# Attention's product with V: which operand is stationary, and where the result lies

## The diff under test

The exponentials become stationary (64 queries at a time, 128 rows of two heads' keys) and V with its ones columns moves, 18 columns wide, 9 for each head. The results of the two batch elements of a pair lie in the two halves of the partitions, queries on partitions. Two banks, one for each half of the heads, take the place of one bank and of `bankB`. The copy to `U` and the transposes back are gone; VectorE divides from the bank, in one multiplication for each half. The transpose of the maxima moves from the start of TensorE's step to behind the first two scores and into `bankA`; the last transposes go to `bankC`.

```diff
-    VC = 32
+    HC = DH + 1
+    VC = 2 * HC
+    HALF = NP * 4 * VC
...
-        O_ps = bank("O")
+        O_ps = [bank("O0"), bank("O1")]
         A_ps = bank("bankA")
-        B_ps = bank("bankB")
...
-            def unnormalised(g, half, prev):
-                act.wait_ge(pv_done[4 * half + 3], g + 1)
-                if prev:
-                    act.wait_ge(ut_done[half], g)
-                nc.scalar.activation(U[:, half, :], O_ps[:, :], ACT.Copy).then_inc(u_ready[half], 1)
...
                 def divide(half):
 
-                    src = (A_ps, B_ps)[half][:, :].rearrange("p (n c) -> p n c", c=VC)
-                    dve.wait_ge(ut_done[half], t - 1)
-                    nc.vector.reciprocal(rden[:, half], src[:, :, R:R + 2]).then_inc(rden_ready[half], 1)
+                    src = O_ps[half][:, 0:HALF].rearrange("p (x c) -> p x c", c=HC)
+                    dve.wait_ge(pv_done[4 * half + 3], t - 1)
+                    nc.vector.reciprocal(rden[:, half].unsqueeze(2), src[:, :, DH:HC]).then_inc(rden_ready[half], 1)
                     dve.wait_ge(rden_ready[half], t - 1)
                     if since(t, 3):
                         dve.wait_ge(ot_done, t - 2)
-                    for h in range(2):
-                        ins = nc.vector.tensor_tensor(
-                            ON[:, :, half, :, h, :],
-                            src[:, :, h * DH:(h + 1) * DH].rearrange("p (n j) d -> p n j d", n=NP),
-                            rden[:, half, :, h].rearrange("p (n j) -> p n j", n=NP).unsqueeze(3)
-                                .to_broadcast([P, NP, 4, DH]), ALU.mult)
-                    ins.then_inc(on_ready[half], 1)
+                    nc.vector.tensor_tensor(
+                        ON[:, :, half].rearrange("p n (x d) -> p n x d", d=DH),
+                        src[:, :, 0:DH].rearrange("p (n x) d -> p n x d", n=NP),
+                        rden[:, half].rearrange("p (n x) -> p n x", n=NP).unsqueeze(3)
+                            .to_broadcast([P, NP, 8, DH]),
+                        ALU.mult).then_inc(on_ready[half], 1)
...
             def values(g, ring, j, prev):
 
+                half = j // 4
                 pe.wait_ge(exp_done[j], g + 1)
-                if j == 4:
-                    pe.wait_ge(u_ready[0], g + 1)
-                elif prev and j == 0:
-                    pe.wait_ge(u_ready[1], g)
-                r = 32 * (j % 4)
-                for b in range(GB):
-                    ins = nc.tensor.matmul(O_ps[r:r + VC, b * L:(b + 1) * L], VB[ring][:, b, j, :],
-                                           E[:, j % 2, b * L:(b + 1) * L], start=True, stop=True)
+                if prev and j % 4 == 0:
+                    pe.wait_ge(on_ready[half], g)
+                for n in range(NP):
+                    at = (n * 4 + j % 4) * VC
+                    for b in range(2):
+                        ins = nc.tensor.matmul(O_ps[half][64 * b:64 * b + 64, at:at + VC],
+                                               E[:, j % 2, (2 * n + b) * L:(2 * n + b + 1) * L],
+                                               VB[ring][:, 2 * n + b, j, :], start=True, stop=True)
                 ins.then_inc(pv_done[j], 1)
...
-                def outputs_back(half):
-                    pe.wait_ge(u_ready[half], t - 1)
-                    for n in range(NP):
-                        ins = nc.tensor.transpose((A_ps, B_ps)[half][:, n * P:(n + 1) * P],
-                                                  U[:, half, n * P:(n + 1) * P], ident[:, :])
-                    ins.then_inc(ut_done[half], 1)
...
                 scores_of_slot(0)
                 scores_of_slot(1)
+                if early:
+                    pe.wait_ge(nmax_lo, t)
+                    if since(t, 3):
+                        pe.wait_ge(yp_copied, t - 2)
+                    else:
+                        pe.wait_ge(v_ready, t + 1)
+                    nc.tensor.transpose(A_ps[:, 0:P // 2].bitcast(bf16),
+                                        nmax_b[:, :, :].rearrange("p a c -> p (a c)"),
+                                        ident_b[:, :]).then_inc(mT_done, 1)
                 values_of_slot(0)
...
                 if late:
                     pe.wait_ge(on_ready[0], t - 1)
                     pe.wait_ge(on_ready[1], t - 1)
+                    if prep:
+                        pe.wait_ge(k_ready, t + 2)
+                    elif since(t, 3):
+                        pe.wait_ge(ot_ready, t - 2)
                     for n in range(NP):
-                        ins = nc.tensor.transpose(B_ps[:, n * P:(n + 1) * P],
-                                                  ON[:, n].rearrange("p a j h d -> p (a j h d)"), ident[:, :])
+                        ins = nc.tensor.transpose(C_ps[:, n * P:(n + 1) * P], ON[:, n].rearrange("p a c -> p (a c)"), ident[:, :])
                     ins.then_inc(ot_done, 1)
```

More of the change, by code:

```diff
@@ L150, in cross_attention_kernel @@
         E = sb("E", [P, 2, COLS])
-        U = sb("U", [P, 2, COLS])
-        rden = sb("rden", [P, 2, NP * 4, 2])
-        ON = sb("ON", [P, NP, 2, 4, 2, DH])
+        rden = sb("rden", [P, 2, NP * 8])
+        ON = sb("ON", [P, NP, 2, 4 * R])
         OT = sb("OT", [P, COLS])
@@ L212, in cross_attention_kernel @@
         pv_done = [sem(f"pv_done{j}") for j in range(HP)]
-        u_ready = [sem("u_ready0"), sem("u_ready1")]
-        ut_done = [sem("ut_done0"), sem("ut_done1")]
         rden_ready = [sem("rden_ready0"), sem("rden_ready1")]
@@ L474, in v_operand @@
                         ins = nc.scalar.activation(
-                            v_dst[64 * h2:64 * h2 + 64, :, b, :, h2 * DH:(h2 + 1) * DH],
+                            v_dst[64 * h2:64 * h2 + 64, :, b, :, h2 * HC:h2 * HC + DH],
                             v_src[64 * b:64 * b + 64, :, :, h2, :], ACT.Copy)
@@ L491, in step @@
                         act.wait_ge(m_in, 16 * (t - 1))
-                    nc.scalar.activation(nmaxT[:, :], B_ps[:, 0:P // 2].bitcast(bf16),
+                    nc.scalar.activation(nmaxT[:, :], A_ps[:, 0:P // 2].bitcast(bf16),
                                          ACT.Copy).then_inc(mT_ready, 1)
@@ L500, in step @@
                 exp_of_slot(3)
-                if late:
-                    unnormalised(t - 2, 1, since(t, 3))
                 if prep:
@@ L528, in step @@
                 exp_of_slot(7)
-                if early:
-                    unnormalised(t - 1, 0, late)
                 if late:
@@ L611, in _ @@
             dve.wait_ge(ada_done, 1)
-            a4 = B_ps[:, :].rearrange("p (a b) -> p a b", a=4)
+            a4 = C_ps[:, :].rearrange("p (a b) -> p a b", a=4)
             nc.vector.tensor_copy(ada[:, 1:4:2, :], a4[:, 1:4:2, :])
@@ L623, in _ @@
             for v in VB:
-                nc.vector.memset(v[0:64, :, :, R:R + 1], 1.0)
-                ins = nc.vector.memset(v[64:128, :, :, R + 1:R + 2], 1.0)
+                nc.vector.memset(v[0:64, :, :, DH:HC], 1.0)
+                ins = nc.vector.memset(v[64:128, :, :, HC + DH:VC], 1.0)
             ins.then_inc(vb_ready, 1)
@@ L710, in step @@
                 maximum_of_slot(2)
-                maximum_of_slot(3)
                 if late:
                     divide(0)
+                maximum_of_slot(3)
                 if prep:
                     spread(1, mid_ready)
+                maximum_of_slot(4)
                 if late:
                     divide(1)
-                maximum_of_slot(4)
                 maximum_of_slot(5)
@@ L726, in step @@
                         dve.wait_ge(yp_done, t - 2)
-                    nc.vector.tensor_tensor(by_batch(OT[:, :]), by_batch(B_ps[:, :]),
+                    nc.vector.tensor_tensor(by_batch(OT[:, :]), by_batch(C_ps[:, :]),
                                             per_batch(fb[:, 2, :], t - 2), ALU.add).then_inc(ot_ready, 1)
@@ L758, in _ @@
             for a in range(4):
-                dst = B_ps[:, a * B:(a + 1) * B]
+                dst = C_ps[:, a * B:(a + 1) * B]
                 cols = slice(a % 2 * H, (a % 2 + 1) * H)
@@ L876, in step @@
                     pe.wait_ge(xT_ready, t + 2)
-                    if since(t, 3):
-                        pe.wait_ge(yp_copied, t - 2)
+                    if early:
+                        pe.wait_ge(mT_ready, t)
                     elif maxima:
@@ L889, in step @@
                 maxima_of_slot(3)
[L890 to L895, removed]
-                maxima_of_slot(4)
[L897 to L902, removed]
+                maxima_of_slot(4)
                 values_of_slot(4)
@@ L905, in step @@
                 if prep:
[L906 to L909, removed]
+                    pe.wait_ge(q_ready, t + 2)
                     for n in range(NP):
@@ L930, in step @@
                     pe.wait_ge(cn_ready, t + 3)
-                    if prep:
+                    if late:
+                        pe.wait_ge(ot_ready, t - 1)
+                    elif prep:
                         pe.wait_ge(k_ready, t + 2)
```

(4 more changed lines are left out.)

## The computation

```python
xq = _ada_ln(x_q, t_vec, Wss_q, bss_q)
xkv = _ada_ln(x_kv, t_vec, Wss_kv, bss_kv)
q = (xq @ Wq + bq).reshape(B, Lq, nh, dh)
kv = (xkv @ Wkv + bkv).reshape(B, Lkv, 2, nh, dh)
k = kv[:, :, 0]
v = kv[:, :, 1]
scores = jnp.einsum('bqhd,bkhd->bhqk', q, k) / jnp.sqrt(jnp.float32(dh))
attn = jax.nn.softmax(scores, axis=-1)
out = jnp.einsum('bhqk,bkhd->bqhd', attn, v).reshape(B, Lq, H)
return x_q + (out @ Wp + bp)
```

## Baseline

| | before |
|---|---|
| time, median of 3 runs (lowest to highest) | 410.91 us (409.75 to 413.15) |
| the profiled execution's own time | 409.02 us |
| its span | 407.2 us |
| TensorE matmul busy | 356.6 us (88%) |
| TensorE weight load busy | 278.1 us (68%) |
| VectorE busy | 252.7 us (62%) |
| ScalarE busy | 213.5 us (52%) |
| GpSimd busy | 166.3 us (41%) |
| granted TensorE clock, mean | 0.987 |

### Its profile

How to read it: one execution, slowest core, us unless ns; L and a number is a source line. 1 busy time by engine, 2 the same in 40 slices (tenths; PEclk the granted TensorE clock), 3 DMA queues, 4 the chain that set the end, 5 groups by cost and what they waited for, 6 DMA issues and landing times.

```text
span 407.2 us, 12459 instructions
## 1 busy us (share of the span) xinstructions
PE 356.6 (88%) x4781; PEld 278.1 (68%) x4781; DVE 252.7 (62%) x773; ACT 213.5 (52%) x450; POOL 166.3 (41%) x334
## 2 busy tenths in 40 slices
PE   4762848879999999799999899999999999999993
PEld 2431434758686868678787768686868777788892
DVE  8264665647768686577777756767676765755112
ACT  1333243737484757457474736565665657553541
POOL 8244443443535445272626235453626262420111
PEclk9999999999999999899999989999999999999998
DMA  4219191929291929366674919394767654550100
GB/s 123 64 39 245 46 241 33 248 59 236 61 252 42 255 60 227 90 146 142 146 171 119 198 32 233 82 215 101 186 130 175 140 135 114 137 139 11 31 28 28
DMA packets 56367, 52.52 MB, mean 129 GB/s; under 512 B 6164, under 2 KB 43928, under 8 KB 56312
## 3 DMA queue, kind: packets, MB, share of 16 engines
q1 hardware_dynamic: 56312, 51.73, 54.0%
HBM read 9.05 MB, written 4.19 MB: 33 GB/s over the span
## 4 chain that ended last, share of the span: by engine, by line
PE 73%; SPq 7%; DMA 6%; DVE 6%; issue 6%; POOLq 0%; POOL 0%; ACT 0%; DVEq 0%
PE O L795 29%; PE S L809 11%; PE T L782 9%; PE bankC L873 5%; PE bankA L881 5%; DMA QS<-parts 4%; PE bankA L911 3%; SPq L302 3%; SPq L310 2%; PE bankC L842 2%; PE bankB L848 2%; PE bankB L921 2%; PE bankA L848 2%; DVE cT L634 2%; DVE bstat L547 1%
## 5 line engine op out<-in xcount | busy, mean ns | idle before, releaser
L795 PE MATMUL O<-E,VB 128*32 128x64 f32 x2048 | 138.8, 222 | 0.0
L662 DVE TENSOR_REDUCE nmax<-S 128x8 f32<-128x512 f32 x128 | 87.9, 689 | 76.7 <-PE S L809 74.5
L795 PEld LDWEIGHTS O<-E,VB 128*32 128x32 f32 x2048 | 118.6, 111 | 18.8 <-issue 12.5
L446 ACT ACTIVATE E<-T 128x512 f32<-128x512 f32 x128 | 76.0, 594 | 90.4 <-PE T L782 75.0
L415 POOL TENSOR_TENSOR Y<-YP,XB 128x512 f32<-128x512 f32 x16 | 20.3, 1268 | 134.6 <-ACT YP L535 134.6
L809 PE MATMUL S<-KS,QS 96*64 96x128 bf16 x1024 | 56.3, 233 | 11.9 <-DMA QS<-parts 10.4
L809 PEld LDWEIGHTS S<-KS,QS 96*64 96x64 bf16 x1024 | 35.5, 114 | 40.3 <-issue 32.3
L782 PE MATMUL T<-QS,KS 100*128 100x64 bf16 x1024 | 49.7, 196 | 0.6 <-DMA QS<-nmaxT 0.6
L461 ACT ACTIVATE parts<-qk 128x512 bf16<-128x512 f32 x32 | 20.0, 626 | 56.0 <-DVE qk L643 56.0
L382 POOL TENSOR_TENSOR qk_res<-qk,parts 128x512 f32<-128x512 f32 x32 | 36.9, 1155 | 30.5 <-ACT parts L461 30.4
L782 PEld LDWEIGHTS T<-QS,KS 100*128 100x128 bf16 x1024 | 38.0, 99 | 9.6 <-DMA QS<-nmaxT 0.8
(11 more groups left out here) (90 smaller groups left out, 412.8 us busy)
## 6 DMA issues: line engine op xcount, KB each, us to landing
KS<-kspread SPq DMA_DIRECT2D x96, 256.0 KB, 4.6
QS<-parts SPq DMA_DIRECT2D x96, 128.0 KB, 4.7
C<-in_ctx_dram SPq DMA_DIRECT2D x16, 256.0 KB, 5.0
X<-in_x_dram SPq DMA_DIRECT2D x16, 256.0 KB, 4.3
out_dram<-Y SPq DMA_DIRECT2D x16, 256.0 KB, 2.5
QS<-nmaxT SPq DMA_DIRECT2D x16, 32.0 KB
KS<-head_ones SPq DMA_DIRECT2D x12, 16.0 KB
wss<-in_L_xcond_Wss_q_dram SPq DMA_DIRECT2D x1, 128.0 KB
```

The source lines that it names most:

```text
L446: nc.scalar.activation(E[:, j % 2, :], T_ps[j % 2][:, :], ACT.Exp, scale=SCALE).then_inc(exp_done[j], 1)
L662: nc.vector.tensor_reduce(nmax[:, :, j, :].rearrange("p h n -> p n h"), S_ps[j % 2][:, :].rearrange("p (n h k) -> p n h k", n=NP, h=2), AX ...
L795: ins = nc.tensor.matmul(O_ps[r:r + VC, b * L:(b + 1) * L], VB[ring][:, b, j, :], E[:, j % 2, b * L:(b + 1) * L], start=True, stop=True)
```

## Forecast, written ahead of the run

TensorE was taken as the bound; 1.18 us of transposes and 1.4 us of value passes gave 2.6 us a step, 41 us over 16 steps; less 6 us, 35 us off 410.91 us: 376 us, range 354 to 400 us.

## On the chip

Slower: a run takes 2.8% more time than it did.

The changed kernel takes 424.59 us (median of 5 executions, 421.94 to 428.31) against 410.91 us before: a ratio of 1.0279, 95% interval 1.0233 to 1.0325, so it is slower by 2.8%. The profiled execution took 424.59 us, with a span of 422.8 us. The clocks in the table are those of the profiled executions; over all runs on record the kernel before had 0.934 to 0.987 and the changed kernel 0.707 to 0.777.

What follows compares the result with a forecast made beforehand.

Steps and rivals of the forecast that it cites:

- TensorE bounds the kernel where the change acts: Product with V: said to be 29% of the chain of waits, with eight slots' value passes holding 8.1 us a step.
- The transposes back, 1.18 us a step, leave TensorE's path: End of the product with V: two groups of back transposes at 0.59 us each are removed, 1.18 us a step.
- A value pass goes from 63 to about 52 ns: Product with V: loading 64 stationary float32 columns sets the pace, saving 11 ns on each of 128 passes, 1.4 us a step.
- the 2.6 us of the forecast: TensorE's step: the removed transposes and the quicker value passes together, 41 us over 16 steps.
- Part will not arrive: Score matmuls' 10.4 us wait for operand DMAs is met earlier; first and last steps are latency-bound: 6 us off the gain.
- The strongest way to the other side: Value passes: load does not overlap moving, 78 ns a pass, 0.74 us a step more, 423 us; slower by over 1%: 0.09.

## Review

### Why the prediction was wrong

The forecast was 376 us (354 to 400), with 83% for faster; the kernel took 424.59 us and is slower by 2.8%. **The main cause is TensorE's clock: its mean fell from 0.987 to 0.742 in the profiled executions, so that the same 295 matmuls of a step that are busy for 15.50 us at the full clock took 25.20 us in a step with a mean of 0.57.** Steps now vary from about 16 to 29 us, where they took 21 to 24 us before. That the clock costs the time, and not the new layout or its waits alone, is shown by moving 64 columns in each value product instead of 18, with the stationary operand, banks, waits and order kept: the clock rose to 0.862 and the time fell from 424.59 to 398.75 us, although nothing was taken off TensorE and more was moved.

Point by point:

- *TensorE bounds the kernel where the change acts.* Right for the kernel before. It stopped being true once the step was short: with the clock held up, by 64 moving columns and earlier input loads, a step takes 17.4 us with 15.5 us of TensorE in it, and the DMAs that bring the operands of the scores set the rest.
- *The transposes back, 1.18 us a step, leave TensorE's path.* Right; those transposes are gone from the trace.
- *A value pass goes from 63 to about 52 ns, which the load of 64 float32 columns sets: 1.4 us a step less.* The direction was right and the size too small. A pass took 36 ns at the full clock, under both values between which the forecast placed it (43 ns from the quickest scores, 60 ns from a load in proportion to its columns), so 128 passes x 27 ns = 3.4 us a step. The proportion did not hold before either: loads of 32 columns for the product with V were busy 118.6 us / 2,048 = 58 ns each. What sets the 36 ns was not tested. Together with the transposes that is 4.6 us, and a step's busy time at the full clock fell by 5.1 us (20.61 to 15.50 us). The saving was nearly twice the 2.6 us of the forecast, so its size is not why the kernel came out slower.
- *Part will not arrive, because score matmuls already wait for their DMAs: 6 us.* This is the step that failed. The waits were seen but priced as idle time only, taken off the gain. They grew (the scores' wait for operands from 10.4 to 27.5 us, the transposes' wait for the scaled context from 8.1 to 18.4 us), and behind them the clock fell to half. In the changed kernel each of the ten falls between 102 and 331 us had 1.0 to 3.1 us of standing still in the 4 us before it. Every term of the sum had been taken from rows at a clock of 0.987, and nothing in it allowed for that level to change.
- *What made the fall last was the change itself.* The kernel before has gaps as well; twice in the steady part of the profiled execution its clock fell, behind pauses of over 2 us, and both times it was back after 3.4 us. The changed kernel stayed at half for up to 27 us on end; with 64 moving columns the longest such stretch between 90 and 375 us was 10.3 us. Not every fall of the changed kernel was long: four of ten lasted 3.4 us too. Before each of its returns TensorE had, within 3 us, worked on matmuls of 128 or 512 moving float32 columns (the projections of queries and keys at a step's start, the transposes and the output projection at its end); it never came back out of 18-column products and scores alone, whereas with 64 moving columns it did (at 372.7 us of that kernel's trace).
- *Filling the gap with thin work did not help.* With 39 more 18-column products put into the gap at the end of each step, TensorE worked 30.8 us without a pause and the clock stayed at 0.50; the kernel took 447.81 us, against 421.31 us with six products of 216 columns in the same place. Nor did the 39 products hold the clock up: three times it fell right behind them, after only 0.5 to 0.7 us of standing still. With 32 columns in each value product instead of 18 it took 413.83 us. The Trainium skill's page "TensorE: Matmul & The Clock Gate" (Part 1, What's actually happening) says that "the default state is throttled, and activity releases the throttle". The trace agrees that work brings the clock back, but not that a busy engine is enough: its busy time in those 30.8 us is 100%.
- *What makes it fall is mostly the gaps.* Issuing the input loads earlier, with 18 columns kept, brought 394.14 us, and stretches of several steps at the full clock at 17 us each. 64 moving columns and the earlier loads together brought 360.45 us, with a clock of 0.957. So the work that the forecast took off TensorE's path does come out as time once the clock is held, 50 us under the kernel before; but that kernel has an edit that the change did not have, and the early loads were not tried on the kernel before, so the 50 us are not all the change's.
- *The strongest way to the other side: load and moving part don't overlap, 78 ns a pass, 423 us.* The time is nearly the measured one by luck. The mechanism is refuted: a pass took 36 ns at the full clock.

What stays open is what in a pass the clock responds to. Only the number of moving columns was varied, and the time fell with it (18, 32, 64 columns: 424.59, 413.83, 398.75 us); what of the rest of the step also counted, the removed transposes above all and the moved transpose of the maxima, was not tried. Nor is it known why a gap of 1 to 3 us was followed by a short fall here and a long one there. Nor was it separated how much of the early loads' gain is shorter waiting and how much the clock.

### What to carry to other kernels

A matmul that is made thinner is paid at the clock that the remaining work can hold, so a sum taken from rows at the full clock needs a second price, at half the clock, for the case that the shortened step opens gaps (here 25.20 us against 15.50 us for the same matmuls of a step). Look for the two together: gaps that a faster engine will open at a step's end, and little moved per pass in what follows them. Where they meet, it can pay to move surplus columns that cost no time, and to issue the loads that end the gap earlier: 424.59 to 360.45 us here.

### What the runs showed of the hardware

Products of 64 stationary float32 columns that go to the two halves of the partitions in turn took 39 ns a pass with 64 moving columns, where 64 moving columns with 32 stationary ones in one place took 63 ns before. 18 moving columns took 36 ns in the same form. By the passes of 512 columns at the full clock, two in 1.06 us, 64 columns one pass after the other would take about 66 ns (an estimate). The Trainium skill's page "TensorE: Matmul & The Clock Gate" (Part 3: Packing small matmuls) says that products in different column groups of the array run at the same time; the 39 ns agree with that, but no run put both products of a pair into one half.

Read in stretches of 0.5 us, the clock was at one of two levels, full or half (2.4 or 1.2 GHz), except in the stretches in which it changed. With the loads issued early and 18 columns kept, four executions of one kernel took 386.60, 391.05, 397.23 and 406.96 us at mean clocks of 0.842, 0.799, 0.775 and 0.730: the lower the clock, the longer the time. In the kernel before, 0.940 and 0.983 stand beside 411.09 and 411.99 us, so a difference of this size does not show in its time.
